# Final layer norm under expert 8: statistics in three groups, low halves ahead of the normalising, patches behind all rows

## What was changed

The same arithmetic is done in another grouping and order. The quads of one step (0 and 1, 2 to 4, 5 to 7) share one variance, one power and one mean product. VectorE's mean product moves behind the low halves of the step, the final addition of three tiles is one instruction in place of two, and behind the last step the additions of the last three quads stand ahead of the patches' statistics, three of which (not two) are begun in advance. On GpSimd the third pair of gathers stands between the first and the second power.

```diff
-        QUADS_OF_STEP = {SL + 1: (0, 1), SL + 2: (2, 3, 4), SL + 3: (5, 6, 7)}
+        GROUPS = ((0, 2), (2, 5), (5, 8))
+        GROUP_OF_STEP = {SL + 1: 0, SL + 2: 1, SL + 3: 2}
 # GpSimd
-                    g.tensor_tensor(rstd_d[:, quad], var_d[:, quad], minus_half[:, 0:QT], ALU.pow)\
+                g.tensor_tensor(rstd_d[:, tiles], var_d[:, tiles], minus_half[:, 0:1].to_broadcast([P, QT * (b - a)]), ALU.pow)\
...
-            patch_deviations(0)
-            patch_deviations(1)
+            for m in range(3):
+                patch_deviations(m)
             pool.wait_ge(stored, 16 * NQ)
             for m in range(SPE):
                 scatter_patch(m)
-                patch_deviations(m + 2)
+                patch_deviations(m + 3)
 # ScalarE
-                for k in QUADS_OF_STEP.get(c - 1, ()):
-                    first_normalised(k)
+                if c - 1 in GROUP_OF_STEP:
+                    done = GROUP_OF_STEP[c - 1]
+                    act.wait_ge(sem("nmr_made"), done + 1)
+                    for k in range(*GROUPS[done]):
+                        first_normalised(k)
 # VectorE
+            def group_begun(g0):      # as quad_begun, with one variance for the group
+            def group_bias(g0):       # one mean product, then last_done of each quad
             def first_done(k):
-                z = row_of(wave(a + 2, a + 3))
-                v.tensor_tensor(z, z, X[:, a + 2, 0:D], ALU.add)
-                v.tensor_tensor(wave(a, a + 2), wave(a, a + 2), X[:, a:a + 2, 0:D], ALU.add).then_inc(sem("out_made"), 1)
+                three = wave(a, a + QT - 1)
+                v.tensor_tensor(three, three, X[:, a:a + QT - 1, 0:D], ALU.add).then_inc(sem("out_made"), 1)
 # VectorE, in expert_step; the low halves h_lo come between the two places
                 rows_lo(gq, c + 1)
-                for k in QUADS_OF_STEP.get(c - 1, ()):
-                    first_bias(k)
...
-                for k in QUADS_OF_STEP.get(c - 1, ()):
-                    last_done(k)
-                for k in QUADS_OF_STEP.get(c - 2, ()):
-                    if c < NST:
+                if c - 1 in GROUP_OF_STEP:
+                    group_bias(GROUP_OF_STEP[c - 1])
+                if c - 2 in GROUP_OF_STEP and c < NST:
+                    for k in range(*GROUPS[GROUP_OF_STEP[c - 2]]):
                         first_done(k)
 # VectorE, behind the last step
-            patch_begun(0)
-            patch_begun(1)
-            for k in QUADS_OF_STEP[SL + 3]:
+            for k in range(*GROUPS[NG - 1]):
                 first_done(k)
+            for m in range(3):
+                patch_begun(m)
             for m in range(SPE):
-                if m + 2 < SPE:
-                    patch_begun(m + 2)
                 patch_done(m)
+                if m + 3 < SPE:
+                    patch_begun(m + 3)
```

More of the change, by code:

```diff
@@ L225, in xattn_moe_kernel @@
         EARLY_SUMS = 2
-        QUADS_OF_STEP = {SL + 1: (0, 1), SL + 2: (2, 3, 4), SL + 3: (5, 6, 7)}
+        GROUPS = ((0, 2), (2, 5), (5, 8))
+        GROUP_OF_STEP = {SL + 1: 0, SL + 2: 1, SL + 3: 2}
+        NG = len(GROUPS)
         assert NT == 32 and HJ == 8 and LAST * SPE >= NT and XR == 2 * SPE and FREE == 0
@@ L728, in _, with deviations @@
                     g.tensor_tensor(X[:, st, 0:D], X[:, st, 0:D], beta_sb[:], ALU.add).then_inc(sem("beta_added"), 1)
[L731 to L735, removed]
-                    g.tensor_tensor(rstd_d[:, quad], var_d[:, quad], minus_half[:, 0:QT], ALU.pow)\
-                        .then_inc(sem("rstd3_made"), 1)
+            def deviations(g0):
+                a, b = GROUPS[g0]
+                tiles = slice(QT * a, QT * b)
+                pool.wait_ge(sem("var3_made"), g0 + 1)
+                g.tensor_tensor(rstd_d[:, tiles], var_d[:, tiles], minus_half[:, 0:1].to_broadcast([P, QT * (b - a)]), ALU.pow)\
+                    .then_inc(sem("rstd3_made"), 1)
             def first_scaled(k):
@@ L746, in patch_deviations @@
                 if m < SPE:
-                    pool.wait_ge(sem("var3_made"), NQ + m + 1)
+                    pool.wait_ge(sem("var3_made"), NG + m + 1)
                     two = slice(2 * m, 2 * m + 2)
@@ L765, in _ @@
             deviations(0)
+            gather_sums(EARLY_SUMS)
             deviations(1)
[L767 to L771, removed]
+            for k in range(*GROUPS[0]):
+                first_scaled(k)
             for m in range(EARLY_SUMS + 1, SPE):
                 gather_sums(m)
-            for k in (5, 6, 7):
-                deviations(k)
-            for k in range(2, NQ):
+            deviations(2)
+            for k in range(GROUPS[1][0], NQ):
                 first_scaled(k)
-            patch_deviations(0)
-            patch_deviations(1)
+            for m in range(3):
+                patch_deviations(m)
             pool.wait_ge(stored, 16 * NQ)
@@ L967, in first_normalised @@
             def first_normalised(k):
-                act.wait_ge(sem("nmr_made"), k + 1)
                 for t in range(QT * k, QT * (k + 1) - 1):
@@ L1780, in pair_stats @@
                     .then_inc(sem("st3_made"), 1)
-            def quad_begun(k):
-                a = QT * k
-                for n in (2 * k + 1, 2 * k):
+            def group_begun(g0):
+                a, b = GROUPS[g0]
+                for n in range(2 * a, 2 * b):
                     pair_stats(n)
-                dve.wait_ge(sem("st3_made"), 2 * k + 2)
-                v.tensor_scalar(var_d[:, a:a + QT].rearrange("p (a b) -> p a b", b=2), st_d[:, 2 * k:2 * k + 2, :, 2],
+                dve.wait_ge(sem("st3_made"), 2 * b)
+                v.tensor_scalar(var_d[:, QT * a:QT * b].rearrange("p (a b) -> p a b", b=2), st_d[:, 2 * a:2 * b, :, 2],
@@ L1789, in quad_begun @@
                                 1.0 / D, EPS_LN, ALU.mult, ALU.add).then_inc(sem("var3_made"), 1)
[L1790 to L1806, removed]
+                for k in range(a, b):
+                    t = QT * (k + 1) - 1
+                    z = row_of(wave(t, t + 1))
+                    v.scalar_tensor_tensor(z, z, st_d[:, t // 2, 1, 1:2], gamma_sb[:], ALU.subtract, ALU.mult)\
+                        .then_inc(sem("z_scaled_dve"), 1)
@@ new lines, in group_bias @@
+            def group_bias(g0):
+                a, b = GROUPS[g0]
+                dve.wait_ge(sem("rstd3_made"), g0 + 1)
+                tiles = slice(QT * a, QT * b)
+                v.scalar_tensor_tensor(nmr_d[:, tiles].rearrange("p (a b) -> p a b", b=2), st_d[:, 2 * a:2 * b, :, 1],
+                                       -1.0, rstd_d[:, tiles].rearrange("p (a b) -> p a b", b=2), ALU.mult, ALU.mult)\
+                    .then_inc(sem("nmr_made"), 1)
+                for k in range(a, b):
+                    t = QT * (k + 1) - 1
+                    dve.wait_ge(sem("z_scaled_dve"), k + 1)
+                    z = row_of(wave(t, t + 1))
+                    v.scalar_tensor_tensor(z, z, rstd_d[:, t:t + 1], X[:, t, 0:D], ALU.mult, ALU.add)
@@ L1840, in patch_done @@
             def patch_done(m):
-                dve.wait_ge(sem("rstd3_made"), NQ + m + 1)
+                dve.wait_ge(sem("rstd3_made"), NG + m + 1)
                 for q in range(2):
@@ L1889, in expert_step @@
                     dve.wait_ge(sem("beta_added"), NT)
-                for k in QUADS_OF_STEP.get(c - 1, ()):
-                    last_done(k)
-                for k in QUADS_OF_STEP.get(c - 2, ()):
-                    if c < NST:
+                if c - 1 in GROUP_OF_STEP:
+                    group_bias(GROUP_OF_STEP[c - 1])
+                if c - 2 in GROUP_OF_STEP and c < NST:
+                    for k in range(*GROUPS[GROUP_OF_STEP[c - 2]]):
                         first_done(k)
-                for k in QUADS_OF_STEP.get(c, ()):
-                    quad_begun(k)
+                if c in GROUP_OF_STEP:
+                    group_begun(GROUP_OF_STEP[c])
                 if c == SL - SPE:
```

## The computation

```python
x = x + xattn(layernorm(x), ctx)             # 4 x 1024 tokens, 256 features, 16 heads
# mixture of experts: 8 experts, 2 of them for each token, hidden size 1024
h = silu(einsum('ecd,ehd->ech', disp, fc1_w) + fc1_b)
y = einsum('ech,ehd->ecd', h, fc2_w) + fc2_b
combined = sum(gates * ybuf[pos], axis=1)
res = hidden + combined                      # hidden = layernorm(x)
out = x + (res - mean(res)) * rsqrt(var(res) + 1e-5) * ln_gamma + ln_beta
```

## Where the time went without the edit

| what | value |
|---|---|
| median of 3 runs | 770.9 us (767.98 to 777.88) |
| the profiled execution, its span | 771.7 us, 770.0 us |
| TensorE, VectorE, ScalarE, GpSimd busy | 89%, 73%, 52%, 57% |
| TensorE's granted clock, 700 to 710 us, 720 to 730 us, 730 to 740 us | 1.00, 0.55, 0.76 |
| TensorE busy, 700 to 710 us, 710 to 720 us, 720 to 730 us | 9.80, 7.01, 1.72 us |
| TensorE before the bias product of fc2 (L1333), waiting for the patch sum L1824, from 680 us on | 12.9 us in 3 waits, the longest 10.1 us |

### Its profile

The page is one execution under the profiler, slowest core; times in us unless marked ns, Lnnn a source line. Parts: engine busy times, 40 slices in busy tenths (PEclk is TensorE's granted clock), DMA queues, the critical chain, the costliest instruction groups (busy, mean ns, idle before and its releaser), DMA issues.

```text
span 770.0 us, 15578 instructions
## 1 busy us (share of the span) xinstructions
PE 683.2 (89%) x5582; PEld 650.4 (84%) x5582; DVE 559.2 (73%) x1120; ACT 399.4 (52%) x886; POOL 438.9 (57%) x565
## 2 busy tenths in 40 slices
PE   4999999999999645999999999999999999999430
PEld 3799999999988435999999989999999999988430
DVE  5578888888788795755656688595885666668861
ACT  6355555555555693444544574464654554857200
POOL 6445765755754317155464578577575465659616
PEclk9699999999999857999999999999999999999765
DMA  9610110110110126045254356464464543474221
GB/s 297 200 38 29 42 42 29 43 43 29 42 43 28 45 73 191 19 81 149 48 131 97 78 121 151 104 140 93 77 151 96 127 83 50 64 261 151 83 82 68
DMA packets 65284, 71.62 MB, mean 93 GB/s; under 512 B 15217, under 2 KB 59505, under 8 KB 65073
## 3 DMA queue, kind: packets, MB, share of 16 engines
q1 hardware_dynamic: 49297, 46.55, 19.0%
q0 software_dynamic: 15200, 23.93, 17.0%
q10 hardware_dynamic: 704, 0.01, 0.0%
HBM read 41.84 MB, written 27.92 MB: 91 GB/s over the span
## 4 chain that ended last, share of the span: by engine, by line
PE 76%; DVE 9%; POOL 5%; issue 4%; DMA 4%; ACT 1%; POOLq 0%; DVEq 0%; ACTq 0%
PE banks L1009 17%; PE banks L1011 16%; PE banks L1010 16%; PE banks L1145 8%; PE banks L1131 5%; PE banks L1119 5%; DMA sum_both<-y_sb,sum_ids 2%; PE banks L1272 2%; PE banks L1181 1%; PE banks L1032 1%; PE banks L1054 1%; DVE oh_lo L1590 1%; DVE oh_id L1586 1%; POOL out L756 1%; POOL sum_both L682 1%
## 5 line engine op out<-in xcount | busy, mean ns | idle before, releaser
L682 POOL DMA_INDIRECT sum_both<-y_sb,sum_ids x70 | 114.9, 1641 | 132.3 <-ACT y_sb L958 116.8
L985 ACT ACTIVATE hraw<-banks,b_now 128x256 f32<-128x256 f32 x320 | 132.0, 476 | 79.8 <-PE banks L1011 78.8
L1009 PE MATMUL banks<-xT_hi,w_hi 128*128 128x256 f32 x560 | 161.8, 289 | 1.7 <-ACT xT_hi L941 1.7
L1011 PE MATMUL banks<-xT_hi,w_lo 128*128 128x256 f32 x560 | 158.6, 283 | 0.0
L1010 PE MATMUL banks<-xT_lo,w_hi 128*128 128x256 f32 x560 | 158.5, 283 | 0.0
L1009 PE MATMUL banks<-w_hi,h_hi 128*128 128x256 f32 x528 | 151.2, 286 | 3.0 <-issue 1.6
L1010 PE MATMUL banks<-w_lo,h_hi 128*128 128x256 f32 x528 | 149.6, 283 | 0.0
L1011 PE MATMUL banks<-w_hi,h_lo 128*128 128x256 f32 x528 | 149.6, 283 | 0.0
L1876 DVE TENSOR_TENSOR h_lo<-hraw,h_hi 128x512 fp32r<-128x512 f32 x160 | 115.2, 724 | 12.1 <-ACT h_hi L965 7.3
L1009 PEld LDWEIGHTS banks<-xT_hi,w_hi 128*128 128x128 f32 x560 | 106.5, 190 | 2.1 <-issue 2.1
L1010 PEld LDWEIGHTS banks<-xT_lo,w_hi 128*128 128x128 f32 x560 | 106.6, 190 | 0.0
(11 more groups left out here) (249 smaller groups left out, 1454.7 us busy)
## 6 DMA issues: line engine op xcount, KB each, us to landing
w1raw<-in_w1T SPq DMA_DIRECT2D x8, 1024.0 KB, 7.0
w2raw<-in_w SPq DMA_DIRECT2D x8, 1024.0 KB, 7.4
xn_rows<-xn SPq DMA_DIRECT2D x32, 128.0 KB, 1.7
sum_both<-xn SPq DMA_DIRECT2D x32, 128.0 KB, 1.8
sum_both<-X SPq DMA_DIRECT2D x8, 512.0 KB, 4.0
X<-in_x SPq DMA_DIRECT2D x2, 1280.0 KB, 12.6
late_rows<-sum_both SPq DMA_DIRECT2D x4, 512.0 KB, 9.1
out<-late_rows SPq DMA_DIRECT2D x4, 512.0 KB, 3.6
```

Source lines behind the costliest of these rows:

```text
L682: g.indirect_dma_start(sum_rows, bass.IndirectOffsetOnAxis(ap=sum_ids[:, st, q:q + 1], axis=0), y_sb[:, u, q, :], None, bounds_check=2 * ( ...
L985: a.activation(hraw[:, j // 2, j % 2, :], banks[:, j // 2, (j % 2) * 256:(j % 2 + 1) * 256], ACT.Silu, bias=b1_now[:, (c // SPE) % 2, j:j ...
L1009: t_.matmul(o, a_hi, b_hi, start=first, stop=False)
L1011: return t_.matmul(o, a_lo, b_hi, start=False, stop=last)
```

## Measured

The edit saved 0.94% of the run time.

The changed kernel takes 765.46 us (median of 20 runs, 761.92 to 770.22), the kernel before 772.87 us over 20 runs beside it: ratio 0.9906, 95% interval 0.9887 to 0.9925, or 7.4 us less. The prediction was 764.5 us, 761 to 769. The profiled execution spans 763.0 us, against 770.0 before.

A forecast was written before the change was run, and what follows sets the result against it. Two stretches were said to set the end: VectorE's list from 711 to 728 us and the stores and scatters behind the last product. 770.9 - 2.5 - 4 = 764.4 us; predicted 764.5, 761 to 769 in 8 of 10 cases.

The forecast's parts named there:

- What binds: End of the kernel: the last product may start only after step 38's patch addition, last in VectorE's list for step 39.
- The tail: Stores and scatters behind the last product: first scatter from 749.62 to about 746.5 us, one power fewer; together about 4 us.
- The list: VectorE, step 39: low halves ahead of the mean product start near 711.3 us; step 38's patch sum 2.5 us sooner (1.5 to 4).
- the 5.2 us hold: VectorE, step 39: one mean-product group takes 5.37 us for three tiny instructions, ending as GpSimd runs out of gamma multiplications.
- the single additions: VectorE's final additions: one instruction a group of four tiles, with no saving of its own stated.
- The shared variances and powers: Variances and powers become fewer, but GpSimd's power grows with its width, so nothing was counted.
- The strongest case against: GpSimd holds VectorE's low halves about 5 us twice over, eating the tail's gain; ends near 773 us; no separate chance given.

## Afterwards

### Why the prediction was right in its sum, and wrong in some of its reasons

The kernel went from 772.87 to 765.46 us, 7.4 us less; the forecast was 6.4 us less, from 770.9 (the median of three runs) to 764.5. As a ratio that is 0.9917, inside the measured 0.9887 to 0.9925. Two stretches behind each other on the path make up the gain. About 4 us, the larger part, come from the tail, the chain of stores and scatters behind the last product: with only the order behind the last product changed in the kernel before, it took 0.9948 of its time, and with only that order put back in the changed kernel 0.9957. The other 3.3 us come ahead of that. There VectorE's list, the work from the start of step 37's patch sum to the start of step 38's, got shorter, and the additions joined from two instructions to one are the part of this that the traces explain.

**What binds: right.** The last product (fc2 of step 39) was said to wait for the patch sum of step 38, which stands last in VectorE's list. TensorE waited 10.1 us for it before (from 718.2 to 728.3 us); after the change it waited 1.8 us. That sum starts at 725.01 us where it started at 727.55, and the product follows within a microsecond in both traces.

**The tail, about 4 us: right in mechanism, and near in size.** The three last additions ahead of the patches' statistics were to let the stores, and so the scatters, begin sooner; and one power fewer stands between scatters. From the last patch sum to the end 28.71 us pass in place of 31.86. The first scatter comes 2.3 us sooner after that sum (forecast: about 3.1), and the train of ten scatters is 0.84 us shorter (forecast: 0.73 and a hand-over). The additions do end 3.4 us sooner after that sum, as forecast. But then the first scatter no longer waits for the stores, whose transfers stop at about 741.2 us; it waits for the first patch, whose normalisation moved behind the additions and ends at 742.95. The forecast did not count that. All four kernels with the new order have 28.7 to 28.9 us in the tail, all six with the old one 31.8 to 31.9. The times give 3.9 and 4.0 us for it, and their intervals hold the traces' 3.1 us as well.

**The list, about 2.5 us: near in size (1.5 to 4 us was the estimate), wrong in reason.** The prediction said that low halves placed ahead of the mean product could start near 711.3 us and take 3.56 us, and that this order would bring the patch sum of step 38 forward. With that order alone the kernel before ran at 1.0004 of its time (0.9977 to 1.0031), and with the mean product put ahead again the changed kernel ran at 0.9909, as it did without. A low half in the place of the mean product can be held just as long: 5.4 us with that order alone, against 5.2 us for the mean product before. In the changed kernel the low halves began at 714.04 us and took 4.48 us: the gathered rows of the patches came later (the patch sum of step 37 waited 3.50 us for them, 1.33 before), and GpSimd was multiplying throughout.

Nor is the 5.2 us hold, from which the forecast started, a steady cost. With only the order behind the last product changed, VectorE's list is the same as before, and its trace shows three mean products in 1.40 us and a list of 14.78 us in place of 17.08. That the patch sum of step 38 came 2.54 us sooner in the traces, as forecast, is therefore luck in part: the list was 5.3 us shorter, of which about 2.3 us are the hold's by that comparison, and it began 2.8 us later.

What the traces show to shorten the list is the smaller number of instructions. VectorE's additions beside GpSimd's multiplications took 0.94 and 1.21 us, alone 0.42 and 0.68: 0.52 or 0.53 us more each, whatever the length. One addition in place of two spares three such waits in step 39: the additions of its three quads took 4.23 us in the changed kernel (720.78 to 725.01) and 5.98 us in a kernel with the shared statistics but two additions for a quad and the old tail (719.41 to 725.39). With full-length multiplications and no long hold, lists take 14.6 to 14.8 us with two additions and 11.8 to 12.7 with one. The prediction named the single additions (as of four tiles; they are of three) and gave them no price of their own. With them as the only change the kernel before ran at 0.9979, an interval that still reaches 1, so in the times their worth is not shown.

The shared variances and powers were put at nothing, because GpSimd's power grows with its width. It does: one power of 12 columns took 2.46 us, three of 4 columns back to back 3.02. Yet the shared variance, power and mean product, with the low halves first and the old tail, ran at 0.9976 (0.9953 to 0.9999), so this term was probably not nothing.

With GpSimd's multiplications cut to 8 columns in the kernel before (the other 248 are left without gamma), three mean products took 0.36 us, the additions 0.41 and 0.69 us, the list 8.46 us instead of 17.08, and the kernel 0.9878 of its time. So the waits are GpSimd's doing. The Trainium skill, "SBUF — State Buffer", section "Who interferes with whom", says that a VectorE instruction with two SBUF inputs contends with a GpSimd instruction that reads SBUF, while one with at most one SBUF input (outside a two-port mode) doesn't. The traces agree: the patch sum, which has its other operand in PSUM, took 0.86 us for two beside GpSimd's full-length multiplications in the kernel with shared statistics and the old tail (at 725.39 us), and 0.86 us with the multiplications cut to 8 columns (at 718.55 us).

**The strongest case against, that GpSimd holds the low halves about 5 us twice over: half true.** The hold of a low half exists, once, in the kernel with only the low halves moved ahead. It didn't come on top of the old one but took its place.

What stays open is how sharing earns its 1.9 us, if it does. Outside the long hold its list (14.58 us) is hardly shorter than the unshared one (14.78). The long hold appears in two of the four traces in which each quad has its own power (the kernel before, and the one with only the low halves moved) and in none of the five with one power for a group. In those two, GpSimd ran its three powers and the nine multiplications behind them without a pause; in the other seven it had waited 0.4 to 1.8 us for a variance just before its last power. That sharing makes the hold rarer would fit, but one trace of each kernel can't show it. The other place of GpSimd's third pair of gathers, which came with the sharing, is a rival that no run separates from it.

### What to carry to other kernels

Where VectorE and GpSimd both work from SBUF, count VectorE's instructions, not only their elements: here each addition paid 0.52 us beside GpSimd's multiplications, so joining two additions of neighbouring tiles shortened VectorE's list by about 2 us in the traces (14.78 to 12.72), and moving the low halves ahead of the mean product showed no gain (1.0004). In a tail in which stores must land before scatters start, put what feeds the stores ahead of work that only the scatters need; that was worth 3.1 us of the trace. The work moved back can then become what the scatters wait for, as it did here. Before building on a long wait in one trace, look for it in a second: the one of 5.2 us was gone in another trace of the same list. And when a sum comes out right, take it apart all the same: the order, which the forecast leaned on, showed no gain alone.

### What was not expected of the hardware

A VectorE instruction can be held across a whole train of GpSimd's instructions: a mean product of 4 columns took 5.2 us (0.15 us in the median) and a low half 5.4 us (0.68 us in the median), while GpSimd ran nine multiplications back to back at 0.70 us each. In the other seven traces with full-length multiplications there was no such hold: VectorE's additions took 0.52 us more each, and multiplications beside VectorE's work mostly 0.7 to 1.2 us. What decides between the two was not found. The Trainium skill, "SBUF — State Buffer", section "SBUF: two separate sides", calls the shared ports an exclusive lock held for a whole instruction. The 0.52 us agrees with a wait for one multiplication (0.70 us) or less; the 5.2 us is longer than seven of them, and there the measurement decides.

TensorE's clock goes with a part of the profiles' difference. The granted clock, by the windows of the kernel before and then of the kernel after (columns: the window, its length, busy time and count of TensorE, its weight loads, VectorE, ScalarE and GpSimd, the granted clock, the DMA share, GB/s):

```profile
728.00:730.00 2.00, 1.72 (x7) 1.53 (x8) 0.42 (x2) 0.00 (x0) 0.00 (x0) 0.50 1.00 341
730.00:732.00 2.00, 2.00 (x11) 2.00 (x11) 0.00 (x0) 0.00 (x0) 0.00 (x0) 0.50 0.40 131
```

```profile
712.00:714.00 2.00, 0.01 (x1) 0.04 (x1) 0.75 (x2) 0.00 (x0) 2.00 (x4) 0.50 0.02 8
714.00:716.00 2.00, 2.00 (x8) 1.77 (x9) 2.00 (x3) 0.00 (x0) 2.00 (x3) 0.50 0.00 0
...
726.00:728.00 2.00, 2.00 (x16) 1.87 (x15) 0.00 (x0) 0.00 (x0) 2.00 (x4) 0.90 0.91 320
728.00:730.00 2.00, 2.00 (x11) 2.00 (x11) 0.00 (x0) 0.00 (x0) 0.43 (x1) 0.50 0.03 8
```

Before, the last product starts after 10.1 us of waiting at a granted clock of 0.50 (1.2 GHz). After, TensorE waits 5.3 us one step earlier, begins that step's product at 0.50, waits only 1.8 us, and starts the last product near the full 2.4 GHz (0.90 from 726 to 728 us), but falls to 0.50 again from 728 to 730. From the patch sum of step 38 to the last patch sum 9.28 us pass after and 10.59 before, 1.31 us of the 7.0 by which the two profiled spans differ. But this stretch took from 9.4 to 10.7 us among the kernels with the old tail and full-length multiplications, too, so no lasting gain is read from it. With the multiplications cut to 8 columns TensorE waited at most 1.1 us, kept a granted clock of 1.00 from 708 to 728 us, and took 7.78 us for it.
